# A three-layer interaction tower: the next block's x0 copies asked for at other places, and the low weights made behind layer 0's last product

### What is the reference?

```python
e = stack([tbl_f[ids[:, f]] for f in range(39)], axis=1)     # 512 x 39 x 16
x0 = xk = e
for idx, (W, b) in enumerate(params):                        # W: 39 x fk x 128, fk = 39, 64, 64
    z = einsum('bhd,bkd,hks->bsd', x0, xk, W) + b[None, :, None]
    z = relu(z)
    if idx != n_layers - 1:
        xk = z[:, :64, :]
        direct.append(z[:, 64:, :])
    else:
        direct.append(z)
logit = sum(concatenate(direct, axis=1), axis=-1)
h = concatenate([logit, dense_ctx], axis=1)
h = maximum(h @ W_top1 + b_top1, 0.0)
h = maximum(h @ W_top2 + b_top2, 0.0)
y = h @ W_top3
```

### What was edited?

In the second half of a body, `heads` for the block after next is called at the begin of layer 2, behind a wait for the last product of layer 0, in place of behind all of layer 2's `x0rep` loads. In the first half it is called in front of the last `x0rep` pair, behind the second staged write and the wait for it. In the prologue VectorE makes the low weights behind the last product of layer 0 in place of behind its third, the stacked tiles' first and the others in reverse order; ScalarE waits for only those low weights whose raw weights lie in the `direct01` buffer (2 of 18), in place of all, before it starts on its groups.

```diff
-            def one_half(run, i, turned):
+            def one_half(run, i, turned, written):
 
                 b = run.b0 + i
-                for at, (n, g) in enumerate(zip(run.find(2, i), GROUPS[2])):
+                if written:
+                    sp.wait_ge(s_prod, run.products(run.find(0, i + 1)[-1]))
+                    heads(b + 2)
+                groups = list(zip(run.find(2, i), GROUPS[2]))
+                for at, (n, g) in enumerate(groups):
+                    if at + 1 == len(groups) and turned is not None:
+                        write_stage(turned, 1)
+                        sp.wait_ge(s_dram, turned * 128 + 32)
+                        heads(b + 2)
                     sp.wait_ge(s_prod, run.products(n))
                     for t in g:
                         load_x0rep(b + 1, t)
                     if turned is not None and at == STAGE_AT:
                         write_stage(turned, 0)
-                if turned is not None:
-                    write_stage(turned, 1)
-                    sp.wait_ge(s_dram, turned * 128 + 32)
 
             with nc.Fori(0, BT - 1, engines=[mybir.EngineType.SP], hint_back_edge=True) as bt:
                 run = Run(body, bt)
-                one_half(run, 0, bt + 1)
-                heads(bt * 2 + 2)
+                one_half(run, 0, bt + 1, False)
                 rest_of_x0b(bt * 2 + 2, run, 2)
-                one_half(run, 1, None)
-                heads(bt * 2 + 3)
+                one_half(run, 1, None, True)
                 rest_of_x0b(bt * 2 + 3, run, 3)
             run = Run(tail, BT - 1)
-            one_half(run, 0, None)
+            one_half(run, 0, None, False)
...
-            act.wait_ge(s_wlow, N_LOW)
+
+            act.wait_ge(s_wlow, max(len(cut_at) - N_CUT, 0))
...
             def low_weights():
 
                 dve.wait_ge(s_whigh, N_HIGH)
-                for l, t in tiles_of("split"):
+                for l, t in tiles_of("stack"):
+                    dve.tensor_tensor(w_stack_low[:, w_at[l, t], :], raw(l, t, MAPS),
+                                      w_stack[0:MAPS, w_at[l, t], :].bitcast(F32), ALU.subtract).then_inc(s_wlow, 1)
+                for l, t in sorted(tiles_of("split"), key=cut_at.get, reverse=True):
                     r = ROWS[l][t]
                     dve.tensor_tensor(w_low[0:r, w_at[l, t], :], raw(l, t, r),
                                       w_high[0:r, w_at[l, t], :].bitcast(F32), ALU.subtract).then_inc(s_wlow, 1)
-                for l, t in tiles_of("stack"):
-                    dve.tensor_tensor(w_stack_low[:, w_at[l, t], :], raw(l, t, MAPS),
-                                      w_stack[0:MAPS, w_at[l, t], :].bitcast(F32), ALU.subtract).then_inc(s_wlow, 1)
...
-                    if run.prologue and n == 2:
+                    if run.prologue and n == len(GROUPS[0]):
                         low_weights()
```

### What does the profiler show before the change?

How to read it: one execution, slowest core, us unless ns; L and a number is a source line. 1 busy time by engine, 2 the same in 40 slices (tenths; PEclk the granted TensorE clock), 3 DMA queues, 4 the chain that set the end, 5 groups by cost and what they waited for, 6 DMA issues and landing times.

```text
span 697.4 us, 7619 instructions
## 1 busy us (share of the span) xinstructions
PE 664.3 (95%) x2047; PEld 372.7 (53%) x2047; DVE 566.4 (81%) x339; ACT 242.9 (35%) x314; POOL 403.1 (58%) x239
## 2 busy tenths in 40 slices
PE   6677999999999999999999999999999999999996
PEld 5533544655455555655455555555555546554554
DVE  7664949987899989987898889997899969984560
ACT  1223323441352425241453227240634145323421
POOL 6573986568589784578559974443444415450440
PEclk9777999999999999999999999999999999999998
DMA  7699965995399937986499739985599539940000
GB/s 205 168 243 230 233 211 123 236 253 162 107 233 234 239 91 182 236 209 175 124 230 233 195 86 218 243 205 177 138 239 242 170 82 234 239 114 0 0 1 2
DMA packets 51018, 121.02 MB, mean 174 GB/s; under 512 B 11391, under 2 KB 23001, under 8 KB 50886
## 3 DMA queue, kind: packets, MB, share of 16 engines
q1 hardware_dynamic: 43463, 115.88, 67.0%
q0 software_dynamic: 4320, 1.11, 1.7%
q10 hardware_dynamic: 3212, 3.77, 1.7%
HBM read 118.17 MB, written 4.91 MB: 177 GB/s over the span
## 4 chain that ended last, share of the span: by engine, by line
PE 69%; DVE 8%; DMA 8%; issue 5%; SPq 5%; POOL 2%; ACTq 1%; ACT 1%; DVEq 0%; POOLq 0%
PE banks L1115 65%; DVE prod L1015 5%; DMA x0b<-x_dram 4%; SPq L520 3%; DMA w_rows<-in_L_rec_w_dram 2%; POOL low L624 2%; DVE low L968 1%; DVE low L964 1%; PE banks L1221 1%; DMA x_dram<-turned 1%; ACTq L466 1%; POOL emb L611 1%; PE banks L1215 1%; PE banks L1214 1%; SPq L491 1%
## 5 line engine op out<-in xcount | busy, mean ns | idle before, releaser
L1115 PE MATMUL banks<-prod,w_whole 128*128 128x512 f32 (+1 forms) x928 | 429.3, 599 | 12.4 <-DVE prod L1015 12.4
L1015 DVE TENSOR_TENSOR prod<-x0rep,banks 128x2048 f32<-128x2048 f32 (+1 forms) x161 | 357.4, 2267 | 29.9 <-PE banks L1115 10.7
L624 POOL TENSOR_TENSOR low<-prod,high 128x1024 fp32r<-128x1024 f32 x96 | 239.5, 2497 | 216.6 <-ACT high L795 144.6
L1115 PEld LDWEIGHTS banks<-prod,w_whole 128*128 128x128 f32 (+1 forms) x928 | 176.2, 192 | 180.1 <-issue 157.7
L795 ACT ACTIVATE high<-prod 128x1024 fp32r<-128x1024 f32 x128 | 134.7, 1057 | 233.8 <-DVE prod L1015 196.9
L611 POOL DMA_INDIRECT emb<-in_tbl_dram,ids_sb x135 | 162.8, 1206 | 54.4 <-issue 38.5
L1115 PE MATMUL banks<-high,w_high 128*128 128x512 f32 x256 | 128.9, 584 | 0.0
L1015 DVE TENSOR_TENSOR prod<-x0b,x0a 117x2048 f32<-117x2048 f32 (+1 forms) x28 | 67.8, 2427 | 33.0 <-DMA x0b<-x_dram 32.0
L1115 PE MATMUL banks<-low,w_high 128*128 128x512 f32 x256 | 89.0, 429 | 3.2 <-POOL low L624 2.0
L1115 PE MATMUL banks<-high,w_low 128*128 128x512 f32 x256 | 80.6, 396 | 0.0
L1115 PEld LDWEIGHTS banks<-high,w_high 128*128 128x128 f32 x256 | 48.9, 191 | 58.7 <-issue 55.6
(11 more groups left out here) (79 smaller groups left out, 182.5 us busy)
## 6 DMA issues: line engine op xcount, KB each, us to landing
x0rep<-x_dram SPq DMA_DIRECT2D x312, 256.0 KB, 10.6
x0b<-x_dram SPq DMA_DIRECT2D x49, 468.0 KB
x0a<-x_dram SPq DMA_DIRECT2D x7, 468.0 KB
emb<-in_tbl_dram,ids_sb POOLq DMA_INDIRECT x135
x_dram<-turned SPq DMA_DIRECT2D x24, 78.0 KB
w_cols<-in_L_rec_w_dram ACTq DMA_DIRECT2D x1, 760.5 KB
w_rows<-in_L_rec_w_dram ACTq DMA_DIRECT2D x1, 760.5 KB
w_whole<-in_L_rec_w_dram SPq DMA_DIRECT2D x1, 576.0 KB
```

The lines of the kernel that those rows point to most:

```text
L624: pool.tensor_tensor(low[:, g.low_slot[k], :], prod[:, g.slot + k, :], high[:, g.high_slot[k], :].bitcast(F32), ALU.subtract).then_inc(s_l ...
L1015: dve.tensor_tensor(dst, in0, in1, ALU.mult).then_inc(s_prod, 1)
L1115: mm = pe.matmul(z[l][:, cols], weights, data[:, cols], start=start, stop=stop)
```

### How long did it take before?

| what | us |
|---|---|
| time before, median of 3 runs | 700.14 (697.03 to 702.07) |
| the profiled execution, its own time | 699.18 |
| its span in the trace | 697.4 |
| TensorE (PE) busy | 664.3 (95%) |
| VectorE (DVE) busy | 566.4 (81%) |
| GpSimd (POOL) busy | 403.1 (58%) |
| ScalarE (ACT) busy | 242.9 (35%) |
| DVE idle before products of x0b, x0a, all in all | 33.0, of it 32.0 until a DMA of x0b |
| PE busy in 0 to 40 | 27.79 of 40 |
| PE busy in 40 to 62 | 15.31 of 22 |
| PE busy in 62 to 92 | 28.57 of 30, DMA share 1.01 |
| PE busy in 92 to 110 | 15.66 of 18 |
| PE busy in 290 to 380 | 88.08 of 90 |
| PE busy in 380 to 470 | 90.00 of 90 |

### What happened to the run time?

New time over old: 1.008, so slower.

The kernel after takes 705.33 us (median of 17 runs, 701.88 to 713.5), the kernel before 700.14 us (17 runs, 696.47 to 702.73). The ratio is 1.008, with a 95% interval of 1.0055 to 1.0106: a small but clear loss. The profiled execution of the kernel after has a span of 703.5 us, against 697.4 us. In its rows VectorE's product is L1019 (L1015 before), the contraction L1119 (L1115), and the low weights are L931 and L927.

What follows compares the result with a forecast made beforehand. TensorE was taken to set the pace in the loop over pairs of blocks, hiding most VectorE idling. 700.14 - 1.0 (earlier copies) - 0.6 (low weights) = 698.5 us, range 694.5 to 702.5 us.

Steps and rivals of the forecast that it cites:

- the pair arrives about when layer 1 asks for it, so this part roughly cancels: Halves turning the next blocks: last x0rep pair lands behind 2.3 MB about when layer 1 asks (326.38 us); roughly no effect.
- the first halves' copies start 3 to 4 us earlier: Halves turning the next blocks: without the last pair's 1 MB in front, staged write's landing and copy request 3 to 4 us earlier.
- the forecast 326 us: Second body's first half: the last pair arrives about when layer 1 asks for it, at 326.38 us in the kernel before.
- its way to slower: Last pair lands 3 us after layer 1 wants it in each of three halves, TensorE waits: 700.14 + 9 = 709 us.
- earlier copies in the loop can give back almost nothing: Loop over pairs of blocks: earlier x0a and x0b give back at most TensorE's 2.3 us of waits; 1.0 us counted.
- the low weights: Prologue: layer 0's last two products start up to 3.9 us earlier, but the x0b transfer isn't moved; 0.6 us counted.

### Why was the prediction wrong?

The prediction was 698.5 us, within 694.5 to 702.5 us; the kernel took 705.33 us, 0.8% more than before (interval 0.55 to 1.06%). That is within 1% of before, to which the prediction gave 0.84, but outside its range and in the other direction.

**The main cause.** In the first half of each body the last `x0rep` pair (1 MB) is now asked for behind x0a and four x0b tiles (2.3 MB), and layer 1's last product waits for it. In 110 to 560 us VectorE waited for `x0rep` 16.2 us in three pieces where it had waited 0; in 110 to 650 us TensorE waited for products 6.8 us in place of 2.3 us. With that order alone put into the kernel before, the time rose to 708.02 us against 699.95 us (ratio 1.0102, 1.0021 to 1.0182). With that order alone taken out of the kernel after, it was 697.65 us against 698.57 us (ratio 0.9992, 0.9967 to 1.0017). With the pair only moved ahead of the x0b tiles, still behind the staged write and its wait, it was 697.01 us against 698.57 us (ratio 0.9974, 0.9945 to 1.0002). So the order of the pair and the four x0b tiles decides; whether the 2.3 MB would make the pair late without the wait for the staged write, which now stands in front of them too, was not run and stays open.

**The step that failed: the pair arrives about when layer 1 asks for it, so this part roughly cancels.** The prediction had the first halves' copies start 3 to 4 us earlier (the request came at 307.92 us and not 312.33 us, 4.4 us earlier: right) and put the whole part at nothing. The time of need was wrong. It was read off the kernel before, where VectorE began layer 1's last product at 326.38 us, but it had stood for 4.43 us in front of the x0 product ahead of that one. This wait shrank to 1.35 us, so VectorE was free for the pair at 322.6 us and waited 4.55 us. The idle time went over to the next input and didn't get shorter.

What counts is TensorE, and it had no slack there in the first two bodies: it already waited 1.13 us for this product. The landing came near the forecast 326 us in the second body, at 327 us, but near wasn't enough. Counted from where the half before it ended (the start of VectorE's sum over `direct01`), layer 1's last product began 1.1, 1.1 and 3.9 us later than in the kernel before (171.10, 327.11 and 483.29 us in place of 173.24, 326.38 and 477.51 us), and in the third body TensorE had some slack. So it waited 2.20, 2.24 and 2.32 us, where it had waited 1.13, 1.13 and 0. The prediction named this as its way to slower, with 3 us in each of three halves and 709 us, but its sum held nothing of it. In the pair of traces the three first halves lost 7.5 us together.

**The clock made it dearer, in part.** Behind the waits of 2.20 and 2.24 us the granted clock fell for some microseconds from 1.00, the level of 2.4 GHz, to the level of 1.2 GHz (0.50 in 174 to 176 us; the mean of 171 to 184 us was 0.87), and eight matmuls took 5.39 us in place of 3.69 us: 1.7 us more each time. Behind 2.32 us of waiting in the third body they took 3.70 us. So the fall isn't certain after such a wait, and no term of the prediction held it. (With the first half's order alone it was likewise mixed: none behind 2.35 us of waiting, a granted clock of 0.88 in the 14 us around and behind one of 4.1 us.) The added waits of 1.1, 1.1 and 2.3 us and the 1.7 us of the first two make 2.8, 2.8 and 2.3 us, against losses of 2.8, 2.1 and 2.6 us. Nothing was run with the clock held, so its share stands on these traces.

**Right: earlier copies in the loop can give back almost nothing.** The prediction counted 1.0 us of the 2.3 us of TensorE's waits. TensorE had been busy for all 90 us in 380 to 470 us, a stretch with a second half in it, so what VectorE no longer waits for x0b (24.0 us became 8.1 us) was hidden. With only the second half's request moved (to the begin of layer 2) in the kernel before, the time was 699.2 us against 699.95 us (ratio 1.0002, 0.9977 to 1.0026).

**Too small in the trace, unresolved in the time: the low weights.** The forecast was a gain of 0.6 us for making them later in the prologue, since the chain of waits goes through an x0b transfer that isn't moved. In the trace the prologue ended 3.2 us sooner. Of this 1.25 us is the start of the first x0 product behind that transfer (91.83 us and not 93.08 us). The change needn't have made it: this start lies between 91.83 and 94.64 us in the four traces with the low weights moved, between 93.08 and 94.65 us in the three without. Another 1.6 us is this product, which got shorter: it took 2.30 us and not 3.93 us, as GpSimd was through with its subtractions. In the kernel before this one ran beside it, from the timeline of GpSimd:

```profile
92.46 2.38 POOL L624 TENSOR_TENSOR low<-prod,high 128x1024 fp32r<-128x1024 f32 x1
```

In all four traces with the low weights moved the first x0 product of block 1 took 2.29 or 2.30 us; in the three without, it overlapped such a subtraction and was longer (the first two took 6.12, 6.70 and 5.82 us together, against 4.6 us for two that nothing lengthens). But with the low weights alone moved the kernel took 698.98 us against 699.95 us, ratio 0.9977 (0.994 to 1.0015): likely 1 to 2 us, not shown to be more than none. The start of VectorE's sum over `direct01` that closes the prologue stood at 104.78, 106.55, 105.57 and 108.04 us with them moved, and at 107.99, 109.15 and 109.06 us without. The sum of the parts by their ratios, about -1.6 us (low weights), 0 (second half) and +7 us (first half), agrees with the +5.2 us measured for all three, but their intervals are wide: -4.2 to +1.0, -1.6 to +1.8 and +1.5 to +12.7 us.

The Trainium skill, "DMA: Bandwidth & Descriptors", section "Queues, rings and completion order", states that each DMA engine consumes the descriptors of its ring in order. The traces agree: behind 2.3 MB asked for by the same engine the pair made VectorE wait in all six first halves of the two kernels with this order, and landed 10.64 to 13.70 us behind its last issue; ahead of the 1.87 MB of x0b it made VectorE wait in none of three first halves. That time is no longer than usual (the median of all `x0rep` loads in 110 to 560 us of the kernel after is 13.1 us); the pair was late because SyncE asked for it later, only from 313.29 us on in the second body, where the kernel before had asked for its last by 298.8 us.

### What carries over to other kernels?

When a transfer is moved forward in one queue, what it overtakes moves back: here a pair of 1 MB that 2.3 MB had overtaken began to hold up its consumer in all three bodies. Take the overtaken tile's slack from the time at which its consumer could run once the change has removed the waits in front of it, and not from the time at which it ran before. Then price it on the engine that sets the pace: VectorE's 16.2 us of new waiting reached TensorE as 4.5 us. Spend an order in the queue on the input that this engine feels (here the last pair, where TensorE already waited 1.1 us in two of three bodies), even if another input shows the longer wait on an engine with slack (24.0 us of waiting for x0b cost nothing that could be measured). A place where the engine that sets the pace already waits a little has no slack at all, and in a body that runs three times the cost comes three times.

### What did the runs show of the hardware?

VectorE's product of x0b and x0a, both in SBUF, took from 2.29 us up to 4.75 us for the same 117x2048 elements, and the long ones overlap GpSimd's subtractions (4.40 us at 162.20 us, beside a subtraction of 2.36 us at 162.09 us). The product of x0rep and a PSUM operand took 2.273 to 2.290 us in all 119 cases, with or without a subtraction beside it. Both rows are of the kernel after, in 110 to 560 us, with minimum, median and maximum in ns:

```profile
L1019 DVE TENSOR_TENSOR prod<-x0rep,banks x119: 2273/2282/2290, 108.8 to 553.6; 128x2048 f32<-128x2048 f32 x119
...
L1019 DVE TENSOR_TENSOR prod<-x0b,x0a x22: 1225/2285/4754, 162.2 to 556.7; 117x2048 f32<-117x2048 f32 x17, 117x1024 f32<-117x1024 f32 x5
```

The Trainium skill, "GPSIMD Engine Reference", section "Specifications", states that GpSimd shares its SBUF interfaces with VectorE, with contention when VectorE's instruction has two SBUF inputs. The two rows agree with that.

An overlap doesn't always lengthen the product. In two cases where the product began first, by 0.47 and 0.96 us, it kept its time and GpSimd's subtraction took longer: 4.06 us in the first, below, and 3.59 us in the second (at 397.73 us, beside a product of 2.30 us at 396.77 us). Where it began only 0.2 us ahead, at 246.59 us, it took 4.75 us. GpSimd's spans are rough, so how the two share isn't settled by this.

```profile
241.15 2.29 DVE L1019 TENSOR_TENSOR prod<-x0b,x0a 117x2048 f32<-117x2048 f32 x1
```

```profile
241.62 4.06 POOL L627 TENSOR_TENSOR low<-prod,high 128x1024 fp32r<-128x1024 f32 x1 [1.43 <-PE banks L1119]
```

The granted clock fell behind a TensorE wait of 2.20 us and of 2.24 us, and did not behind ones of 2.32 us and 2.35 us, nor behind the waits of 1.13 us in the kernel before. The length of the wait alone doesn't tell which will be followed by a fall.
